# A mixture-of-experts block on one core: the dispatch that turns the router's scores into row tables is rewritten

## The chip, the cores and the metric

One core of one Trainium2 chip runs the whole block as a single program. The metric is the device time of one execution in microseconds. The kernel is written engine by engine by hand: SyncE (SP) issues most DMAs, GpSimd (POOL) small work and the indirect DMAs, ScalarE (ACT), VectorE (DVE) and TensorE (PE) the rest, and semaphores order them. Each engine runs its own list strictly in the order in which the code is written.

## The reference

```python
x = x + experts_by_token_id(layernorm(x), ids, ctx)        # 4 experts, weights = ctx[e]
x = x + ffn0(layernorm(x), ...)                            # 32 routed experts + 2 shared units
x = x + attention(layernorm(x), ctx, mask)
x = x + ffn1(layernorm(x), ...)                            # 8 routed experts + 1 shared unit
# ffn0, for each of the 1024 tokens (256 features):
scores = sigmoid(xf @ gate_w.T)                            # 32 experts in 8 groups of 4
group_scores = scores.reshape(-1, 8, 4).max(-1)
_, gidx = top_k(group_scores, 4)                           # the 4 best groups
_, idx = top_k(masked, 6)                                  # 6 best experts inside them
w = take(scores, idx); w = w / w.sum(-1) * 2.5
y = sum over the 6 chosen experts of w * (silu(x w11) * (x w33)) w22
shared = silu(xf @ sw1.T) * (xf @ sw3.T) @ sw2.T           # hidden width 256 = 2 units of 128
```

## The kernel before, in words

The 1024 tokens are 8 tiles of 128 rows, in two halves h of 4 tiles. `x` stays in SBUF. Most products are made as three fp32r matmuls (`split_product`: high times high, high times low, low times high); ACT rounds the high part, DVE or POOL subtracts to get the low part.

**First block.** 16 groups g of `hidden(g)`, silu (ACT), `masked(g)` (DVE, two instructions), rounding (`round_a`, ACT), `split_a` (POOL) and `down_a(g)` (PE). Inside it, for the shared units of ffn0, ACT rounds the weights (`round_gate_up`, `round_down`) and DVE makes their low parts (`rest_gate_up`, `rest_down`, lines 917 and 922). At g = 9 PE transposes the first half's sums (`turn_sums(1, 0)`), which ACT copies out of PSUM in `evac_y` (line 580) after its rounding for group 11.

**Norm and routing.** For each half: add the sums to x, `moments`, `inverse_std` on POOL, norm (lines 585 and 905), `turn_norm` transposes, ACT copies hT and rounds it, PE makes 32 logits per token (`logits`, line 1599), ACT loads its sigmoid table and writes `scores` (line 691), DVE runs `route_groups`, `route_experts` and `choose`: maxima of eight and their indices, the indices compared with an iota, and sums of the matches in `sel`, the 0/1 matrix of 1024 tokens by 32 experts. PE also makes the shared units: `gate_up(0, g, ...)` for four groups and `down_shared(h, ...)`.

**Dispatch.** The 6144 (token, choice) pairs are sorted by expert into 48 packs of 128 rows, with ones-and-triangle matmuls over `sel`: count per expert (`cnt_row`), rank (`place()`: `key`, the eight largest in `slot8`, the pack number `slot_d` and the row in the pack `slot_m`). `table(t)`, once for each of the 8 tiles, writes one-hot matrices: `at_col` (pack), `at_row` (row in the pack, one instruction for each of the 6 choices) and `col_code` (two codes times `at_col`, one of them by ACT: `code_q`); `table_part(t)` on PE multiplies them, so that PSUM holds for each pack row which token row it takes. `fills`, `item_values` and `item_places` make from the counts the 79 items (an expert and a pack each) and their addresses. `table_rows` writes `row_from` and `row_to` (lines 1193 to 1201).

**Items.** POOL gathers the 48 packs of normed rows from HBM (`gather`, line 522, eight buffers) and scatters the finished packs (line 529). PE transposes pack rows (`turn_rows`, line 1739), and for each item makes the up products (line 1756), a transpose (1764) and the down product (1770, fp32, 256 columns, two instructions). SP writes zeros into `y_pack` in four pieces (`zero_packs`, line 399), and DVE adds each item's result into it. Behind the items come the read-back of the scattered rows, attention and ffn1, which the diff does not touch.

## Time and profile before

| | |
|---|---|
| median of 3 runs | 415.26 us (415.23 to 417.31) |
| profiled execution | 416.15 us, its span 414.4 us |
| busy: PE, DVE, ACT, POOL | 337.5, 271.9, 173.6, 171.9 us of the span |
| first block | to about 65 us |
| norm, routing, shared units | about 65 to 93 us |
| ranks and tables, until the row numbers stand | about 93 to 115 us |
| first gathers and first items | about 115 to 135 us |
| items | about 135 to 262 us |
| read-back, attention, ffn1 | about 262 to 414 us |

The span runs from the first to the last instruction; 1.75 us of the profiled execution lie around it. A row of the timeline gives an instruction's start and its duration; on PE, DVE and ACT the next instruction can begin before the one ahead has ended, so that the pitch from start to start is what a queue of them costs. In brackets stands how long the engine was idle before the instruction, and for what.

### The profile page before, as it was taken

What the parts mean: (1) busy time and instruction counts of PE and PEld (TensorE: products, weight loads), DVE (VectorE), ACT (ScalarE), POOL (GpSimd) and SP (SyncE); (2) the same over time, 40 slices, a digit from 0 to 9 for tenths busy, and PEclk for the clock granted to TensorE, in tenths of its full rate; (3) what the DMA queues carried; (4) which work ended last, traced back from release to release, by engine and by line L of the source; (5) the groups of instructions that cost most, each with busy time, mean ns of one, the idle gap of its engine ahead of it and who ended that gap; (6) DMA issues with size and microseconds to landing.
All of it is one profiled execution on the core that took longest, in us unless ns stands there. A gap on an engine that the chain in (4) does not pass through costs nothing.

```text
span 414.4 us, 6166 instructions
## 1 busy us (share of the span) xinstructions
PE 337.5 (81%) x1607; PEld 269.6 (65%) x1607; DVE 271.9 (66%) x802; ACT 173.6 (42%) x407; POOL 171.9 (41%) x197
## 2 busy tenths in 40 slices
PE   7898789694468999999799999102699997999995
PEld 6687677483256788887578787001477785888773
DVE  4999784759961566555468786569848646556463
ACT  4546454523312556555344333003166653443332
POOL 5346561413166555617776657302203131342231
PEclk9999999777565999999999999655669996999999
DMA  7994010450359622203322222599002124656603
GB/s 241 426 421 171 1 53 0 122 235 0 127 171 348 205 78 85 82 28 102 103 101 92 87 80 89 176 399 376 1 0 78 20 39 97 138 106 102 106 5 102
DMA packets 25920, 53.77 MB, mean 130 GB/s; under 512 B 2720, under 2 KB 18976, under 8 KB 24864
## 3 DMA queue, kind: packets, MB, share of 16 engines
q1 hardware_dynamic: 21280, 40.81, 31.0%
q0 software_dynamic: 4608, 12.59, 9.1%
q8 instruction: 14, 0.23, 0.2%
q14 instruction: 18, 0.15, 0.1%
HBM read 38.58 MB, written 8.52 MB: 114 GB/s over the span
## 4 chain that ended last, share of the span: by engine, by line
PE 41%; DVE 12%; DMA 12%; issue 5%; POOL 4%; ACT 4%; SPq 2%; DVEq 0%; ACTq 0%; POOLq 0%
PE ps L1756 14%; PE ps L1770 7%; PE ps L1488 4%; DMA ctx_sb<-ctx_dram 4%; DMA coef<-coef_dram 4%; PE ps L1490 4%; PE ps L1489 4%; DMA xg<-hn_dram,row_from 3%; PE ps L1739 2%; PE ps L1764 2%; DVE at_row L1183 2%; SPq L422 2%; POOL xg L522 2%; POOL ye_dram L529 2%; PE ps L1807 1%
## 5 line engine op out<-in xcount | busy, mean ns | idle before, releaser
L487 POOL TENSOR_TENSOR act_lo<-act,act_hi 128x512 fp32r<-128x512 f32 x38 | 52.2, 1385 | 99.6 <-ACT act_hi L625 68.3
L1756 PE MATMUL ps<-wx,xs 128*128 x316 | 84.5, 391 | 3.2 <-ACT xs L778 2.1
L1756 PEld LDWEIGHTS ps<-wx,xs 128*128 128x128 f32 x316 | 57.7, 195 | 10.9 <-issue 4.8
L522 POOL DMA_INDIRECT xg<-hn_dram,row_from x48 | 45.8, 955 | 33.3 <-PE ps L1739 20.2
L529 POOL DMA_INDIRECT ye_dram<-y_pack,row_to x48 | 46.8, 975 | 29.5 <-DVE y_pack L1330 18.7
L1312 DVE COPY actT_e<-ps 128x128 f32<-128x128 f32 x79 | 22.9, 290 | 40.4 <-PE ps L1764 39.4
L1770 PE MATMUL ps<-wx,actT_e 128*128 x158 | 48.2, 388 | 0.0
L1330 DVE SCALAR_TENSOR_TENSOR y_pack<-ps,in_item,y_pack 128x256 f32 x79 | 38.1, 483 | 11.3 <-issue 4.8
L1520 PE MATMUL ps<-ident,hn 128*128 128x128 f32 x64 | 13.6, 320 | 33.9 <-DVE hn L905 31.4
L1488 PE MATMUL ps<-hT_hi,w_hi 128*128 128x512 f32 x88 | 36.5, 414 | 3.8 <-DVE prod L949 3.1
L785 ACT ACTIVATE sil_e<-ps 128x128 f32<-128x128 f32 x79 | 21.8, 276 | 39.7 <-PE ps L1756 39.7
L1489 PE MATMUL ps<-hT_lo,w_hi 128*128 128x512 f32 x88 | 35.3, 401 | 0.0
L1490 PE MATMUL ps<-hT_hi,w_lo 128*128 128x512 f32 x88 | 35.3, 401 | 0.0
L778 ACT ACTIVATE xs<-xgT 128x256 f32 x79 | 32.3, 409 | 6.3 <-issue 4.3
L1520 PEld LDWEIGHTS ps<-ident,hn 128*128 128x128 f32 x64 | 7.5, 155 | 40.3 <-issue 30.6
L771 ACT ACTIVATE xgT<-ps 128x256 f32<-128x256 f32 x48 | 18.4, 383 | 35.5 <-PE ps L1739 35.5
L585 ACT ACTIVATE hn<-x,shift,rstd 128x256 f32<-128x256 f32 x16 | 9.5, 598 | 45.0 <-POOL shift L479 45.0
L1770 PEld LDWEIGHTS ps<-wx,actT_e 128*128 128x128 f32 x158 | 24.0, 192 | 6.1 <-issue 0.4
L949 DVE TENSOR_TENSOR prod<-sil,ps 128x512 f32<-128x512 f32 x32 | 21.8, 681 | 7.3 <-ACT sil L611 6.5
L1319 DVE TENSOR_TENSOR act_e<-sil_e,ps 128x128 f32<-128x128 f32 x79 | 22.0, 279 | 5.7 <-ACT sil_e L785 5.4
L474 POOL TENSOR_SCALAR veps<-meanvar 128x2 f32<-128x2 f32 x16 | 3.8, 240 | 52.6 <-DVE meanvar L900 52.2
L1739 PE MATMUL ps<-ident,xg 128*128 128x128 f32 x96 | 19.3, 283 | 6.8 <-DMA xg<-hn_dram,row_from 6.8
(217 smaller groups left out, 726.4 us busy)
## 6 DMA issues: line engine op xcount, KB each, us to landing
wx<-wx_dram SPq DMA_DIRECT2D x8, 1536.0 KB, 14.5
y_in<-ye_dram SPq DMA_DIRECT2D x4, 1536.0 KB, 12.0
w_raw<-w_dram SPq DMA_DIRECT2D x11, 384.0 KB, 5.8
coef<-coef_dram SPq DMA_DIRECT2D x7, 512.0 KB, 8.7
y_pack<-zeros SPq DMA_DIRECT2D x1, 2560.0 KB, 19.1
y_pack<-zeros SPq DMA_DIRECT2D x1, 2048.0 KB, 9.3
x<-x_dram SPq DMA_DIRECT2D x4, 256.0 KB, 3.8
ctxT_a<-ctxT_dram SPq DMA_DIRECT2D x4, 256.0 KB, 6.3
```

The source lines that it names most:

```text
L487: pool.tensor_tensor(act_lo[:, s, h, :], act[:, b, :], act_hi[:, s, h, :].bitcast(F32), ALU.subtract).then_inc(act_lo_done[j], 1)
L522: pool.indirect_dma_start(out=xg[:, c % NG, :], out_offset=None, in_=hn_dram, in_offset=bass.IndirectOffsetOnAxis(ap=row_from[:, c:c + 1], ...
L529: pool.indirect_dma_start(out=ye_dram, out_offset=bass.IndirectOffsetOnAxis(ap=row_to[:, c:c + 1], axis=0), in_=y_pack[:, D * c:D * c + D] ...
L778: a.activation(xs[:, i % 2, :], xgT[:, bass.ds(at, D)], ACT.Copy).then_inc(xs_done, 1)
L1312: v.tensor_copy(actT_e[:, i % 2, :], ps[:, 4 + i % 2, 0:P]).then_inc(actT_done, 1)
L1330: v.scalar_tensor_tensor(y_pack[:, bass.ds(at, D)], ps[:, 6 + i % 2, 0:D], in_item[:, i:i + 1], y_pack[:, bass.ds(at, D)], ALU.mult, ALU.a ...
L1488: pe.matmul(dst, w_h, m_h, start=start, stop=False)
L1489: pe.matmul(dst, w_h, m_l, start=False, stop=False)
L1490: return pe.matmul(dst, w_l, m_h, start=False, stop=stop)
L1739: mm = pe.transpose(ps[:, c % 2, P * k:P * k + P], xg[:, c % NG, P * k:P * k + P], ident[:, :])
L1756: mm = pe.matmul(ps[:, 2 + i % 2, 0:2 * P], xs[:, i % 2, P * c:P * c + P], wx[:, bass.ds(w_at[i] + 2 * P * c, 2 * P)], start=(c == 0), sto ...
L1770: pe.matmul(ps[:, 6 + i % 2, 0:D], actT_e[:, i % 2, :], wx[:, bass.ds(w_at[i] + GU, D)], start=True, stop=True).then_inc(dn_done, 1)
```

## The change: what it does

**Choices.** `max_index`, the comparisons with an iota and the sums go. In their place `match_replace` overwrites the found maxima by a marker (4.0), and one comparison with the marker gives the groups that are out, then `sel`. Two small memsets pad the list of maxima. `choose`, `where` and the tables `iota_b`, `iota_ek` go; `weigh` compares `key` with `slot8` itself.

```python
-                for t in range(TH):
-                    v.wait_ge(route[0], at + 1 + t)
-                    v.max_index(top_i[:, TH * h + t, :], top_v[:, TH * h + t, :],
-                                s_cand[:, TH * h + t, :]).then_inc(route[0], 1)
-                v.tensor_copy(top_b[:, r, :], top_i[:, r, :]).then_inc(route[0], 1)
-                v.tensor_reduce(w_sum[:, r], top_v[:, r, 0:K0], AX_X, ALU.add).then_inc(route[0], 1)
...
-                v.tensor_tensor(pick[:, :, :, :], iota_ek[:, :, :].unsqueeze(1).to_broadcast(four),
-                                top_b[:, r, 0:K0].unsqueeze(2).to_broadcast(four), ALU.is_equal).then_inc(pick_done, 1)
-                    v.tensor_reduce(sel[:, r, :], pick[:, :, :, :], AX_X, ALU.add).then_inc(sel_done, 1)
+                v.memset(top_v[:, r, K0:8], LEAST).then_inc(route[0], 1)
+                v.wait_ge(route[0], at + TH + 1)
+                for t in range(TH * h, TH * h + TH):
+                    v.match_replace(out=s_left[:, t, :], in_to_replace=top_v[:, t, :], in_values=s_cand[:, t, :],
+                                    imm_value=TAKEN).then_inc(route[0], 1)
+                v.wait_ge(route[0], at + 2 * TH + 1)
+                v.tensor_scalar(sel[:, r, :], s_left[:, r, 0:NE], TAKEN, None, ALU.is_equal).then_inc(sel_done, 1)
```

**Tables.** Eight calls of `table` become three, for tiles 0 to 3, 4 and 5, 6 and 7. The choice k is now the innermost dimension of all tables, everything is bf16, and `table_part` reads its operands with a step of 6 elements (12 bytes).

```python
+        TABLES = [(0, 4), (4, 6), (6, 8)]
...
-                for k in range(K0):
-                    row = v.tensor_scalar(at_row[:, K0 * t + k, :], iota_b[:, :], slot_m[:, t, k:k + 1], None, ALU.is_equal)
+                v.tensor_tensor(at_row[:, t0:t1, :, :], iota_k[:, 1:P + 1, :].unsqueeze(1).to_broadcast(rows),
+                                slot_m[:, t0:t1, :].unsqueeze(2).to_broadcast(rows), ALU.is_equal).then_inc(code_step, 1)
...
+                for t in range(t0, t1):
+                    for k in range(K0):
+                        mm = pe.matmul(ps[:, 2, 256:256 + 2 * PACKS].rearrange("p (a c) -> p a c", a=2),
+                                       at_row[:, t, :, k], col_code[:, t, :, :, k],
```

`iota_k` (774 bf16 elements) is made by DVE between the blocks, behind a wait for the first block's last `down_a`.

**Shared units.** The second product is one fp32 matmul on `act_sh` and the raw weights; `round_down`/`rest_down` of ffn0, the rounding on ACT and the POOL products (line 511) and low parts of the shared units go. `times_up_shared` is one DVE instruction per group.

```python
-                        mm = split_product(y_bank(t // 2, h)[:, place:place + D], act_hi[:, u, h, at:at + P],
-                                           act_lo[:, u, h, at:at + P], w_hi[:, u, GU:WC], w_lo[:, u, GU:WC],
-                                           u == 0, u == SH[0] - 1)
+                        mm = pe.matmul(y_bank(t // 2, h)[:, place:place + D], act_sh[:, 2 * h + u, at:at + P],
+                                       w_raw[:, u, GU:WC], start=(u == 0), stop=(u == SH[0] - 1))
```

**Orders.** On ACT, `norm_odd(1, 2)` moves ahead of the second silu. On SP the third and fourth piece of zeros change places, and the bigger one (20 packs, 2.5 MB) now waits for the row numbers alone. PE and ACT run two packs ahead of the items instead of three:

```python
-            sp.wait_ge(act_lo_done[1], 4)
+            sp.wait_ge(act_done[1], 4)
             zero_packs(0)
             zero_packs(1)
+            sp.wait_ge(rows_done, 2)
+            zero_packs(3)
             sp.wait_ge(y_turned[2], NP)
-            sp.wait_ge(rows_done, 2)
             zero_packs(2)
-            zero_packs(3)
...
             for i in range(ITEMS):
-                if i + 3 < PACKS:
-                    turn_rows(i + 3)
+                if i + 2 < PACKS:
+                    turn_rows(i + 2)
```

DVE behind the first block, before: the choices of half 0 (`gmax`, `top_v`) stand ahead of the sums and moments (L886, L897) of the second half.

```order
L1073 TENSOR_TENSOR s_cand<-s_in,gmax 128x128
L886 TENSOR_TENSOR x<-x,ps 128x512
L931 TENSOR_TENSOR act<-sil,ps 128x512
L897 BN_STATS stats<-x 128x6 x2
L900 BN_AGGR meanvar<-stats 128x2 x2
L886 TENSOR_TENSOR x<-x,ps 128x512
L897 BN_STATS stats<-x 128x6 x2
L900 BN_AGGR meanvar<-stats 128x2 x2
L931 TENSOR_TENSOR act<-sil,ps 128x512
L905 TENSOR_SCALAR hn<-x,meanvar,rstd 128x256 x2
```

The same place now:

```order
L869 BN_STATS stats<-x 128x6 x2
L872 BN_AGGR meanvar<-stats 128x2 x2
L1016 TENSOR_REDUCE g_max<-scores 128x4x8
L1020 MAX top_v<-g_max 128x8 x4
L1022 MEMSET top_v 128x4x4
L1025 MATCH_REPLACE g_left<-top_v,g_max 128x12 x4
L1028 TENSOR_SCALAR g_out<-g_left 128x32
L1032 TENSOR_TENSOR s_cand<-scores,g_out 128x4x32
L877 TENSOR_SCALAR hn<-x,meanvar,rstd 128x256 x2
```

The moments come first, the choices behind them, and the products of the shared units (L931 before) have moved behind the experts' choice.

DVE at the tables, before: two of the eight tables.

```order
L1180 TENSOR_TENSOR at_col<-iota_f,slot_d 128x288
L1183 TENSOR_SCALAR at_row<-iota_b,slot_m 128x128 x6
L1186 TENSOR_TENSOR col_code<-at_col,pick_f 128x6x48
L1124 SCALAR_TENSOR_TENSOR fill_a<-ps,halfway 32x4
L1127 TENSOR_SCALAR fill<-fill_a 32x4
```

Now, with the product of a shared group between two tables:

```order
L1130 TENSOR_TENSOR at_col<-iota_k,slot_d 128x1152
L1132 TENSOR_TENSOR at_row<-iota_k,slot_m 128x3072
L1135 TENSOR_TENSOR col_code<-at_col,pick_b 128x4x288
L1072 SCALAR_TENSOR_TENSOR fill_a<-ps,halfway 32x4
L1075 TENSOR_SCALAR fill<-fill_a 32x4
L1077 TENSOR_TENSOR items_row<-fill 32x128
L1225 TENSOR_TENSOR act_sh<-sil,ps 128x512
L1130 TENSOR_TENSOR at_col<-iota_k,slot_d 128x576
L1132 TENSOR_TENSOR at_row<-iota_k,slot_m 128x1536
L1135 TENSOR_TENSOR col_code<-at_col,pick_b 128x2x288
```

PE from the last shared gate/up group on, now (before, half 0's down products stood ahead of the counts, and nothing but `fills`' two small matmuls between tables 0 and 1):

```order
L1591 MATMUL ps<-w_raw,act_sh 128x256 x4
L1677 MATMUL ps<-col_code,at_row 128x96 x24
L1687 MATMUL ps<-items_row,tri 32x2
L1688 MATMUL ps<-items_row,tri 32x2
L1591 MATMUL ps<-w_raw,act_sh 128x256 x4
L1677 MATMUL ps<-col_code,at_row 128x96 x12
L1693 MATMUL ps<-spread,ones_f 128x320
L1677 MATMUL ps<-col_code,at_row 128x96 x12
L1591 MATMUL ps<-w_raw,act_sh 128x256 x8
```

The down products of half 0 now lie between the table products, and those of half 1 stay behind the last of them.

## Rows read from the trace of the kernel before

**Rows 1.** Chain that ended last, routing to first items: start us, us, what

```profile
79.58 3.62 PE ps L1599 x16
...
95.94 0.46 DVE at_col L1180
...
113.74 0.65 PE ps L1713 x6
...
115.11 0.20 DVE row_from L1201
...
116.22 1.23 POOL xg L522
...
120.26 7.67 DMA xg<-hn_dram,row_from
...
128.66 1.71 PE ps L1756 x4
```

**Rows 2.** Timeline of DVE, choices of half 1 and ranks

```profile
83.55 0.29 DVE L1044 TENSOR_REDUCE gmax<-scores 128x32 f32<-128x128 f32 x1 [0.73 <-ACT scores L691]
...
86.89 0.18 DVE L1084 FIND_INDEX8 top_i<-top_v,s_cand 128x8 uint32<-128x32 f32 x1
...
87.37 0.18 DVE L1084 FIND_INDEX8 top_i<-top_v,s_cand 128x8 uint32<-128x32 f32 x1
...
87.88 0.56 DVE L1097 TENSOR_TENSOR pick<-iota_ek,top_b 128x768 bf16<-128x768 bf16 x1
88.47 0.95 DVE L1101 TENSOR_REDUCE sel<-pick 128x128 bf16<-128x768 bf16 x1
...
92.88 0.42 DVE L1106 SCALAR_TENSOR_TENSOR key<-ps,sel 128x256 f32<-128x256 f32 x1 [0.95 <-PE ps L1696]
...
94.22 1.22 DVE L1113 TENSOR_SCALAR slot_a<-slot 128x48 f32<-128x48 f32 x1
```

**Rows 3.** Timeline of DVE, one undisturbed table and the next

```profile
106.02 1.05 DVE L1183 TENSOR_SCALAR at_row<-iota_b,slot_m 128x128 bf16<-128x128 bf16 x6
...
107.36 0.44 DVE L1180 TENSOR_TENSOR at_col<-iota_f,slot_d 128x288 bf16<-128x288 f32 x1
107.73 2.07 DVE L1183 TENSOR_SCALAR at_row<-iota_b,slot_m 128x128 bf16<-128x128 bf16 x6
```

**Rows 4.** Timeline of POOL at the same place

```profile
107.26 1.68 POOL L487 TENSOR_TENSOR act_lo<-act,act_hi 128x512 fp32r<-128x512 f32 x1 [7.46 <-ACT act_hi L748]
```

**Rows 5.** Timeline of PE: first of 12 gate/up matmuls, and what follows them

```profile
88.29 0.55 PE L1488 MATMUL ps<-hT_hi,w_hi 128*128 128x512 f32 x1
...
91.26 0.35 PE L1686 MATMUL ps<-ones,sel 128*32 128x2 bf16 x8
```

**Rows 6.** Windows of 2 us; behind POOL's share the granted clock

```profile
78.00:80.00 2.00, 0.82 (x4) 0.59 (x5) 0.60 (x5) 1.55 (x4) 0.51 (x1) 0.59 0.64 231
...
98.00:100.00 2.00, 0.50 (x8) 0.26 (x6) 1.98 (x5) 0.53 (x1) 1.73 (x1) 0.71 0.00 0
```

**Rows 7.** Timelines of DVE and PE in the first block

```profile
42.82 1.51 DVE L922 TENSOR_TENSOR w_lo<-w_raw,w_hi 128x256 fp32r<-128x256 f32 x1
...
48.66 1.09 PE L1504 MATMUL ps<-ident,yT 128*128 128x128 f32 x8 [2.42 <-ACT yT L580]
```

**Rows 8.** DMA issues: KB each (where equal), median us from issue to landing

```profile
y_pack<-zeros SPq DMA_DIRECT2D x1, 2560.0 KB, 19.1
...
xg<-hn_dram,row_from POOLq DMA_INDIRECT x48, 2.8
```

**Rows 9.** Timeline of PE, the wait for the last gathered pack

```profile
207.62 0.44 PE L1739 MATMUL ps<-ident,xg 128*128 128x128 f32 x2 [0.75 <-DMA xg<-hn_dram,row_from]
```

**Rows 10.** Chain that ended last, full-clock down pair and two items behind the gathers

```profile
159.69 0.43 PE ps L1770 x2
...
209.49 0.86 PE ps L1756 x4
210.90 0.86 PE ps L1756 x4
```

More of the change, by code:

```diff
@@ L185, in block_kernel @@
         act = sb("act", [P, 2, HW])
+        with ExitStack() as tables:
+            iota_k = sb("iota_k", [P, P + 1, K0], BF16, of=tables)
+            at_col = sb("at_col", [P, TH, PACKS, K0], BF16, of=tables)
         act_hi = sb("act_hi", [P, 2, 2, HW], F32R)
+        with ExitStack() as shared:
+            act_sh = sb("act_sh", [P, 2 * U[0], HW], of=shared)
         with ExitStack() as setup:
@@ L283, in block_kernel @@
         wx_loaded = sem("wx_loaded")
-        pick_done, sel_done, count_done, cnt_done, rank_done = (sem(n) for n in ("pick", "sel", "count", "cnt", "rank"))
+        sel_done, count_done, cnt_done, rank_done = (sem(n) for n in ("sel", "count", "cnt", "rank"))
         slot_step, code_step, code_q_done = sem("slot_step"), sem("code_step"), sem("code_q")
@@ L1090, in choose @@
[L1090 to L1101 removed]
+                for t in range(TH * h, TH * h + TH):
+                    v.max(top_v[:, t, :], g_max[:, t, 0:GROUPS]).then_inc(route[0], 1)
@@ new lines, in route_groups @@
+                v.wait_ge(route[0], at + 1 + TH)
+                v.memset(top_v[:, r, TOP_GROUPS:8], LEAST).then_inc(route[0], 1)
+                v.wait_ge(route[0], at + 2 + TH)
+                for t in range(TH * h, TH * h + TH):
+                    v.match_replace(out=g_left[:, t, :], in_to_replace=top_v[:, t, :], in_values=g_max[:, t, :],
+                                    imm_value=TAKEN).then_inc(route[0], 1)
+                v.wait_ge(route[0], at + 2 + 2 * TH)
+                v.tensor_scalar(g_out[:, r, :], g_left[:, r, 0:GROUPS], TAKEN, -2.0, ALU.is_lt,
+                                ALU.mult).then_inc(route[0], 1)
@@ L1286, in _ @@
             route_experts(0)
+            times_up_shared(0, 0, 0)
+            times_up_shared(1, 1, 1)
             turned_lo(1, 1)
-            choose(0)
             route_groups(1)
             route_experts(1)
-            choose(1)
             v.wait_ge(count_done, 1)
             v.tensor_copy(cnt_row[:, :], ps[0:NE, 3, 0:1].to_broadcast([NE, P])).then_inc(cnt_done, 1)
+            times_up_shared(2, 0, 0)
             place()
-            for t in range(NT):
-                table(t)
-                if t == 0:
-                    fills()
-                if t == 2:
-                    item_values()
+            table(0)
+            fills()
+            times_up_shared(3, 1, 0)
+            table(1)
+            item_values()
+            table(2)
             table_rows()
-            where()
             item_places()
@@ L1668, in _ @@
             logits(0)
+            turn_sums(1, 1)
             pe.wait_ge(wgu_lo[0], 1)
             pe.wait_ge(lo_done, SPLIT[1] + 2)
-            gate_up(0, 0, 0, 0, 0, before=None, between=lambda: turn_sums(1, 1))
+            gate_up(0, 0, 0, 0, 0, before=None)
             pe.wait_ge(wgu_lo[0], 2)
@@ L1729, in _ @@
                       start=True, stop=True).then_inc(item_sums, 1)
-            for t in range(3, NT):
-                table_part(t)
+            table_part(2)
             down_shared(1, range(TH))
```

289 lines of the change are left out of this document (118 added, 171 removed).

## The prediction, made before the changed kernel was run

> **What bounds the kernel now.** I read the chain that ended last first, then the timelines of DVE, PE and POOL from 40 to 135 us, then the granted clock in windows of 2 us. The stretch that the diff rewrites is one long serial chain. From the first table to the last, the chain stands on DVE: at 95.94 us with `at_col` of table 0, at 113.74 us with the last six table matmuls, at 115.11 us with `row_from`; only then can POOL gather, at 116.22 us, and the steady work of the items begins with the second item's up products at 128.66 us [rows 1]. DVE has no gap in it, PE waits. Behind that start the items are paced by PE and by POOL's queue, and nothing there depends on the absolute time, so what the start gains reaches the end.
>
> **Step A, the first block.** DVE is busy throughout here and PE stalls once: 2.42 us until ACT has copied `yT` [rows 7], which stands on ACT behind the rounding for group 11, which waits for DVE's `masked(11)`. The two `rest_down` go from DVE ahead of it; one took 1.51 us, pitch 1.43, where a 256-wide subtraction needs about 0.35: POOL's `act_lo` ran beside it [rows 7]. Not all 2.9 us come back, since the next masked product meets the same POOL instruction; I walk the queue and get `masked(11)` about 2 us earlier, and 0.3 us more from `iota_b` and `iota_ek`. PE's stall is the cap, with that 0.3. **A = 2.3 us** (0 to 2.7). ACT's two `round_down` were not on this path; silu and rounding wait for DVE anyway.
>
> **Step B, up to the first table.** Worked with A set aside, on the old time axis.
> - The moments now stand ahead of the choices on DVE, and the norm ahead of the second silu on ACT, so the limit becomes PE's second gate/up group, now about 75.1 us, as `turn_sums(1, 1)` (0.85 us) stands ahead of the first group and must wait for `yT`. Eight transposes follow, and hT is copied from about 76.05 instead of 78.44 us: 2.4 us.
> - The logits of half 1 took 3.62 us [rows 1], at the lower clock: the granted clock was 0.59 in the window at 78 us [rows 6], after PE had done little for some four us. With one gap of about 1.2 us in its place I expect 2.4 GHz and 1.8 us; then ACT's copies and table load (3.4 us behind the first copy) end last, and scores are there near 79.8 instead of 83.5 us: 1.3 us more.
> - The choices of half 1 ran from 83.55 to 89.42 us, 5.87 us [rows 2]. A found-index pair has a pitch of 0.16 us [rows 2]. The changed list is one reduction (0.3), eight `max` (0.7), eight `match_replace`, two memsets (0.25 together), three small operations (0.8). `match_replace` is in no row; its neighbour is the index pair, which also loads eight values and scans the same row. From below 0.16 us, from above twice that (0.32). I take 0.16: 3.35 us in all, 2.5 us less; at the upper end 1.3 us less gained. The memset's price, too, I take from small DVE instructions.
> - From `sel` to `key`: 89.42 to 92.88 us, 3.46 us [rows 2], as PE still had half 0's down products and a gate/up group ahead of the counts. Twelve gate/up matmuls took 3.0 us [rows 5]. Now the group starts by 79.8 and is done at 82.5, before `sel` at 83.15, and only count, copy and rank matmul are left, 1.3 us. 2.15 us. The product of group 2 (0.68 us) on DVE lies beside the rank matmul.
> - `place()` took 3.06 us, with `slot_a` at 1.22 us [rows 2] against 0.2 for its like: POOL's `act_lo` ran then. That POOL work goes: 1.05 us.
> **B = 9.5 us**: the first table starts at 86.4 instead of 95.94.
>
> **Step C, the tables.** One undisturbed table cost 1.34 us from `at_row` to the next `at_col`, and 0.37 for that: 1.71 [rows 3]. Eight make 13.7 us. Two of the eight stretched, as the second shown here to 2.07 us [rows 3], right while POOL's `act_lo` ran at 107.26 [rows 4], which costs about 1 us each; fills and item values are 1.8 us.
> The new instructions are not in the trace, but `pick` is their like: bf16, the second operand repeated over a middle dimension, six choices innermost. 768 elements took 0.56 us, while the sum over the same 768 took 0.95 [rows 2]. The difference is what half the cycles cost, so 0.52 ns an element and 0.08 fixed in a queue. 3072 elements make 1.66 us, 1152 make 0.67, 1536 and 576 make 0.86 and 0.37. Table 0: 3.0, tables 1 and 2: 1.6 each, 6.2 us. With fills and item values (1.85) and group 3's product (0.68) DVE is done at 95.1. From below it cannot be faster than that; from above, at one element per cycle, 8448 elements at 0.5 ns more are 4.5 us more.
> POOL's instructions beside the tables are gone, so no blocked `at_row`. PE must keep up: gate/up of group 3 ends at 87.4, half of half 0's down products (0.43 us each at 2.4 GHz [rows 10]) at 89.1, 24 table matmuls of 0.053 at 90.8, the other half at 92.7, twelve more at 93.4, the value matmul at 94.2, the last twelve from 95.1 to 95.8. It waits for DVE each time, by 0.4 us at the least. Then five small instructions as before: `row_from` ends at 96.7 instead of 115.3. **C = 9.1 us**, so 18.6 with B.
> The Trainium skill speaks against this layout. SBUF — State Buffer, section "Door 1: The DMA port swizzle", says that accesses reach full speed only with at least two hits on a 16-byte line, and PE now takes every sixth bf16, so hardly more than one per line. By that rule the table matmuls cost more than 0.053 us; at four times the price C would be 2.8 us and the forecast 398. No row here has PE read with a step, so no trace of before bears on it.
>
> **Step D, the first items.** From `row_from` at 115.3 to 128.66 are 13.35 us. A gather comes back in 2.8 us in the median [rows 8], but the fourth took 7.67 us [rows 1], as by then two big pieces of zeros were on the same DMA engines, the one of 2.5 MB landing 19.1 us behind its issue [rows 8]. Now 2.5 MB are issued with the row numbers, ahead of gather 0. So gather 0 lands at +0.9+7.6 = 8.5, gather 1 at 9.75, the first item's up products (half clock, 1.7) end at 11.8, and the second's start at 12.2. **D = 1.1 us.** The registers are loaded by then. From below, all gathers behind all zeros: +22, so -9; from above, 3 us landings: second item at +7.5, so +6.
>
> **Step E, the gather queue.** In the late gathers POOL alternates gather and scatter, and PE waits for pack 47 until 207.62 us [rows 9]. That queue starts from the 32nd result and is not moved. With two packs of lead PE has one item more behind it when pack 47 comes, and an item costs 1.41 us there [rows 10]. **E = 1.4 us** (0 to 1.5).
>
> **The sum.** 2.3 + 9.5 + 9.1 + 1.1 + 1.4 = 23.4 us. The span of 414.4 becomes 391.0; with the 1.75 us around it the profiled 416.15 becomes 392.75. The median of the runs is 0.9 lower than that execution, so 391.9: I say 392. DVE's cast of `iota_k` (about 0.85 us) and two memsets are hidden, as DVE waits there from 66 to 69 us for `turn_sums`; without that cover they would cost 1 us. The extra sum in `choice_weights` (0.2 us) lies beside the last scatters.
>
> **The rivals.**
> - **PE's clock stays low through the tables.** At 98 us it fell after some three us of little work [rows 6]. At 1.2 GHz group 3 takes 5.2 us, each pair of fp32 halves 0.86: PE then ends last, and `row_from` stands at 103.9, 7 us later: 399. For it: PE waits on every table. Against: no wait above 1 us. The same result, a late PE, would follow from strided reads at four times the price: 0.21 us for each of 48 matmuls, 6.3 us on the path, 398. Chance 0.22 for the two.
> - **DVE does not run the tables at two elements per cycle:** 4.5 to 5 us more, 397. Against it is `pick`, the same pattern. 0.08.
> - **The zeros starve the gathers**, and the second item starts 3 to 9 us later than I say: 395 to 401. For it: 2.5 MB now stand ahead of gather 0. 0.12.
> - **The gathers come through before the zeros do**: 3 us landings, 387. 0.10.
> - **Slower than before:** strided reads cost PE so much that all 48 table matmuls lie on the path. It decides from 23.4/48 = 0.49 us extra per matmul, ten times the pitch now. At 0.6 us extra it would be 421. 0.01. That the change does nothing (0.01) would need DVE not to be on the path, and the chain speaks against it.
>
> The forecast itself has 0.46, within 389.5 to 395. The range 387 to 400 leaves out the worst of the starved gathers and what is faster still. The measurement tells 0.5% (2 us) from no change: faster 0.98, same 0.01, slower 0.01.
>
> **What would show it.** A: PE's wait for `yT` under 0.5 us. B: `sel` of half 1 within 3.4 us of its scores, the first table 11 to 12 us earlier in all, no half clock at the logits. C: `at_row` of 3072 in 1.75 us; table matmuls with a pitch of 0.05 to 0.06 us; `row_from` near 94. D: 12 us from there to the second item's up products. E: one item between pack 47 and its use fewer. Wrong it would be by a granted clock of 0.5 at the tables, table matmuls above 0.1 us, or gathers over 8 us.

## The result, and the profile after

| | before | after |
|---|---|---|
| median of the timed runs, us | 415.25 (4 runs, 414.43 to 417.31) | 399.51 (4 runs, 398.25 to 402.96) |
| ratio, 95% interval | | 0.9629 [0.9564, 0.9693] |
| profiled execution, its span, us | 416.15, 414.4 | 398.83, 397.1 |
| mean granted clock of PE | 0.891 | 0.935 |
| first `at_col` begins, us | 95.94 | 84.91 |
| `row_from` ends, us | 115.30 | 98.53 |
| second item's up products begin (timeline), us | 128.45 | 111.88 |
| last scatter issued, us | 263.32 | 244.13 |

The change makes the kernel 15.7 us faster by the medians, 17.3 us by the spans of the profiled executions, where 23.4 us were forecast for the span. Timed again in a later comparison it took 399.44 us (396.36 to 402.55) against 416.67, ratio 0.9632 [0.9581, 0.9683]; two of these six runs count as slow, and the four fast ones have a median of 398.88.

The chain that ended last, after the change, in the stretch of [rows 1] (start us, us, what):

```profile
73.99 1.08 ACT hT L587 x2
...
77.42 0.29 ACT scores L682
...
81.25 0.24 DVE sel L1049
...
82.89 0.43 DVE key L1054
...
84.91 0.76 DVE at_col L1130
85.67 1.67 DVE at_row L1132
87.34 0.68 DVE col_code L1135
...
88.16 3.36 PE ps L1677 x24
...
91.64 1.92 PE ps L1591 x8
93.57 1.59 PE ps L1677 x12
95.16 0.73 PE ps L1693 x2
95.89 1.72 PE ps L1677 x12
...
98.33 0.20 DVE row_from L1150
...
99.45 8.32 DMA xg<-hn_dram,row_from
```

Before, this stretch of the chain stood on DVE from the first table to the last [rows 1]. Now it leaves DVE at 88 us and stands on PE until the last table product: 24 table matmuls in 3.36 us, so 0.14 us each where 0.053 was forecast, then the down products of two token tiles (x8, since each fp32 product is two instructions), then twelve table matmuls in 1.59 us, the value product, and the last twelve in 1.72 us. From the second table on DVE, which was to be the bound, waits for PE instead. Timeline of DVE (start us, us, line, what; in brackets the wait before it and what ended it):

```profile
85.59 1.75 DVE L1132 TENSOR_TENSOR at_row<-iota_k,slot_m 128x3072 bf16<-128x3072 bf16 x1
...
97.63 0.21 DVE L1142 COPY code_q<-ps 128x48 f32<-128x48 f32 x1 [2.99 <-PE ps L1677]
```

`at_row` of four token tiles took 1.75 us (pitch 1.67), as worked out from `pick` in [rows 2]; all nine table instructions did. The last copy waited 2.99 us for PE's products.

The choices, same engine (the answer to the found-index pairs of [rows 2]):

```profile
78.60 0.09 DVE L1025 MATCH_VALUE_LOAD g_left<-top_v,g_max 128x8 f32 x1
78.68 0.15 DVE L1025 MATCH_REPLACE8 g_left<-top_v,g_max 128x12 f32<-128x12 f32 x1
78.75 0.08 DVE L1025 MATCH_VALUE_LOAD g_left<-top_v,g_max 128x8 f32 x1
...
80.47 0.09 DVE L1046 MATCH_VALUE_LOAD s_left<-top_v,s_cand 128x8 f32 x1
80.55 0.18 DVE L1046 MATCH_REPLACE8 s_left<-top_v,s_cand 128x34 f32<-128x34 f32 x1
80.65 0.08 DVE L1046 MATCH_VALUE_LOAD s_left<-top_v,s_cand 128x8 f32 x1
```

A `match_replace` is a load and a replacement, with a pitch of 0.15 us over 12 values and 0.17 over 34: the lower bound of the prediction was near. And in the first block PE's wait for `yT`, 2.42 us in [rows 7], is 0.31:

```profile
46.31 1.09 PE L1452 MATMUL ps<-ident,yT 128*128 128x128 f32 x8 [0.31 <-ACT yT L571]
```

The two large transfers of zeros (KB each, us to landing; in [rows 8] the larger took 19.1). The larger is issued with the row numbers, ahead of the first gather at 99.45 us; the smaller waits for the shared units' products and is issued at 102.2 us, when two gathers are out:

```profile
y_pack<-zeros SPq DMA_DIRECT2D x1, 2560.0 KB, 12.5
y_pack<-zeros SPq DMA_DIRECT2D x1, 2176.0 KB, 19.8
```

### The profile page after: what moved, and what is told of

Its sections match the earlier page's. It is cut to its first block, busy times and chain, and to the rows that moved or that the text cites. A ratio compares the mean times of both kernels' runs of the same rounds, so it can differ in the third digit from the quotient of the medians.

```text
span 397.1 us, 6032 instructions
## 1 busy us (share of the span) xinstructions
PE 331.0 (83%) x1595; PEld 264.8 (67%) x1595; DVE 256.0 (64%) x722; ACT 170.9 (43%) x394; POOL 164.3 (41%) x191
## 4 chain that ended last, share of the span: by engine, by line
PE 43%; DVE 16%; DMA 16%; POOL 7%; ACT 7%; issue 6%; SPq 2%; DVEq 1%; ACTq 0%; POOLq 0%
PE ps L1720 14%; PE ps L1734 6%; DMA coef<-coef_dram 4%; DMA ctx_sb<-ctx_dram 4%; PE ps L1436 4%; DMA xg<-hn_dram,row_from 4%; PE ps L1438 4%; PE ps L1437 4%; POOL ye_dram L520 3%; PE ps L1703 2%; DMA w_raw<-w_dram 2%; SPq L427 2%; PE ps L1728 2%; DVE prod L921 2%; PE ps L1677 2%
## 5 line engine op out<-in xcount | busy, mean ns | idle before, releaser
L1720 PE MATMUL ps<-wx,xs 128*128 x316 | 83.5, 387 | 0.9 <-DVE act_e L1267 0.4
L492 POOL TENSOR_TENSOR act_lo<-act,act_hi 128x512 fp32r<-128x512 f32 x34 | 47.2, 1402 | 81.4 <-ACT act_hi L616 60.8
```

The lines of the kernel that those rows point to most:

```text
L492: pool.tensor_tensor(act_lo[:, s, h, :], act[:, b, :], act_hi[:, s, h, :].bitcast(F32), ALU.subtract).then_inc(act_lo_done[j], 1)
L1720: mm = pe.matmul(ps[:, 2 + i % 2, 0:2 * P], xs[:, i % 2, P * c:P * c + P], wx[:, bass.ds(w_at[i] + 2 * P * c, 2 * P)], start=(c == 0), sto ...
```

## The experiments

Eleven edited kernels were run, and the changed kernel once more. All of them share the code behind the last scatter, and the time of this code varies by itself: from the issue of the last scatter to the end of the span it took 151.1 us before, 153.0 in the first trace after, and 148.6 to 153.5 in the twelve that follow. So a single time says little, and I compare stretches of the traces. The kernels were timed in groups, each beside the kernel before, whose median was 414.23 us beside e1, e2, e5 and e8, 413.27 beside e11, e12, e4 and e6, and 416.67 beside after_again, e3, e13 and e14, for 415.25 in the first comparison; a time of one group can't be compared with a time of another to better than these differences. e1_steps (403.29 us, one run) is left out of the table, as its extra matmuls stand in the stretch of the tables. The marks of all runs, in us; the third column is the stretch of the tables, the fifth that from `row_from` to the last scatter:

| kernel | first `at_col` | to the end of `row_from` | second item after `row_from` | `row_from` to last scatter | median time (runs) |
|---|---|---|---|---|---|
| before | 95.94 | 19.36 | 13.15 | 148.0 | 415.25 (4) |
| after | 84.91 | 13.62 | 13.35 | 145.6 | 399.51 (4) |
| after_again | 84.85 | 13.62 | 13.07 | 145.8 | 398.88 (4) |
| e2_zeros_late | 84.82 | 13.62 | 6.8 | 143.2 | 394.37 (4) |
| e5_down_late | 86.22 | 12.57 | 11.6 | 143.7 | 395.48 (4) |
| e8_pairs | 84.93 | 15.44 | 13.3 | 145.7 | 399.15 (1) |
| e11_col_pairs | 85.42 | 10.87 | 13.2 | 145.7 | 393.83 (4) |
| e12_zeros_parts | 88.45 | 15.20 | 6.8 | 138.7 | 392.41 (5) |
| e4_rest_down | 86.96 | 13.62 | 13.5 | 146.0 | 396.87 (1) |
| e6_zeros_before | 84.76 | 13.61 | 11.6 | 145.1 | 394.52 (1) |
| e3_lead3 | 86.30 | 13.61 | 14.1 | 147.4 | 398.58 (1) |
| e13_all | 84.66 | 11.28 | 10.7 | 141.7 | 390.96 (6) |
| e14_rows_first | 88.09 | 10.03 | 11.5 | 142.3 | 391.12 (6) |

**The price of a step in PE's operands.** My theory was that the table matmuls are dear because their operands are read with a step of six elements, above all the weights.

e1_steps, the changed kernel with 48 more matmuls, six forms of eight, ahead of the value matmul:

```
+            for steps in [(1, 1), (2, 2), (6, 1), (1, 6), (6, 6), (8, 8)]:
+                for i in range(8):
+                    pe.matmul(*mm16(i, *steps), start=True, stop=True)
```

> The changed kernel with 48 matmuls more on PE, between the second table product (L1677 x12) and the value matmul; nothing reads their results, and the rest is as it was. All are 128x128 bf16 weights by 96 bf16 columns, eight of each form, taken from the filled part of at_row: element step of the weights and of the moving operand (1,1), (2,2), (6,1), (1,6), (6,6), (8,8), in this order. My theory: the table matmuls cost 0.14 us instead of 0.053 because the reads of operands whose elements lie 12 bytes apart are slow, and the weights (128 columns) are the dearer part: (1,1) 0.05 to 0.06 us each, (6,1) and (6,6) 0.13 to 0.14, (1,6) between 0.06 and 0.11, (2,2) 0.05 to 0.08, (8,8) like (6,6) or a little more. Rival: the price lies in what is the same in all forms (96 columns over two rows of PSUM, the change of weights at each matmul); then all six forms cost 0.13 to 0.14. The time of the kernel is longer by about 5 us and says nothing.

Timeline of PE, one row for each form in that order (start us, us from the first's start to the last's end):

```profile
97.00 0.52 PE L1701 MATMUL ps<-at_row 128*128 128x96 bf16 x8
...
97.36 0.51 PE L1701 MATMUL ps<-at_row 128*128 128x96 bf16 x8
...
97.71 0.54 PE L1701 MATMUL ps<-at_row 128*128 128x96 bf16 x8
...
98.08 1.20 PE L1701 MATMUL ps<-at_row 128*128 128x96 bf16 x8
...
99.10 1.26 PE L1701 MATMUL ps<-at_row 128*128 128x96 bf16 x8
...
100.17 1.60 PE L1701 MATMUL ps<-at_row 128*128 128x96 bf16 x8
```

Read from start to start. Packed, eight take 0.36 us (0.045 each). A step of two elements in both costs nothing (0.35). A step of six in the weights alone costs next to nothing (0.37). A step of six in the moving operand alone costs 1.02 us (0.128 each), and in both 1.07 (0.134). With a step of eight the last row lasts longer still (0.18 each, from the first start to the last). The clock was 1.00 throughout. So the price is the step, against the rival, but it is the moving operand's, not the weights'. That half of my theory fell. TensorE's clock does not set this price: in the kernel with late down products below the granted clock was 0.50 from 90 to 100 us, and twelve table matmuls there took 1.77 us, against 1.75 in the changed kernel at 1.00.

e8_pairs, `at_row` by pairs of choices, so that the weights step over two elements:

```
-        at_row = sb("at_row", [P, NT, P, K0], BF16, of=dispatch)
+        at_row = sb("at_row", [P, NT, K0 // 2, P, 2], BF16, of=dispatch)
...
-                                       at_row[:, t, :, k], col_code[:, t, :, :, k],
+                                       at_row[:, t, k // 2, :, k % 2], col_code[:, t, :, :, k],
```

> The changed kernel with at_row laid out by pairs of choices (token tile, pair, row, choice in the pair), so that PE's weights step over 2 elements (4 bytes) instead of 6 (12 bytes); col_code, the moving operand, still steps over 6. My theory: the price of a table matmul lies mostly in the step of its weights: 0.14 us falls to 0.06 to 0.10, and a table of four tiles (24 matmuls) to 1.5 to 2.4 us from 3.36; DVE's at_row keeps 1.75 us for 3072 elements if pairs are enough for its 16-bit rate, or takes up to 3.3 us if they aren't; row_from ends 1 to 3 us earlier in the first case and 0 to 2 later in the second. Rival: it is the moving operand's step, and PE's 3.36 us stay.

Timelines of PE and DVE:

```profile
88.69 3.29 PE L1679 MATMUL ps<-col_code,at_row 128*128 128x96 bf16 x24 [0.93 <-DVE col_code L1137]
```

```profile
85.61 2.27 DVE L1132 TENSOR_TENSOR at_row<-iota_k,slot_m 128x3072 bf16<-128x3072 bf16 x1
```

PE gains nothing (3.29 for 3.36 us), as the six forms say, and DVE loses half a microsecond on 3072 elements. `row_from` ends 1.8 us later, but only 0.5 of that belongs to the edit, as it stands at the end of the first table's matmuls: behind them the granted clock fell (0.57 from 92 to 96 us), and the down products took 3.46 us for 1.99. For PE the rival was right.

e11_col_pairs, the same for the moving operand:

```
-            at_col = sb("at_col", [P, TH, PACKS, K0], BF16, of=tables)
+            at_col = sb("at_col", [P, TH, K0 // 2, PACKS, 2], BF16, of=tables)
...
-            col_code = sb("col_code", [P, NT, 2, PACKS, K0], BF16, of=dispatch)
+            col_code = sb("col_code", [P, NT, K0 // 2, 2, PACKS, 2], BF16, of=dispatch)
...
-                                       at_row[:, t, :, k], col_code[:, t, :, :, k],
+                                       at_row[:, t, :, k], col_code[:, t, k // 2, :, :, k % 2],
```

> The changed kernel with at_col and col_code laid out by pairs of choices, so that the moving operand of the table matmuls steps over 2 elements (4 bytes) instead of 6; at_row, their weights, keeps its step of 6. By the run with the six forms the moving operand's step makes the price (0.129 us against 0.043 to 0.047), so 24 table matmuls should take 1.1 to 1.4 us instead of 3.36, DVE's column tables about 1.3 times 0.76 us (as at_row did by pairs), some 0.7 us more in all, and row_from should end 1.0 to 2.5 us earlier than 98.53; time 397 to 399. Rival: the price isn't the step but the row at_row and col_code stand in together (both read at once); then 24 take over 3 us again, and the kernel is 0.5 to 1 us slower than 399.5.

Timelines of PE and of DVE:

```profile
88.82 1.30 PE L1683 MATMUL ps<-col_code,at_row 128*128 128x96 bf16 x24 [0.58 <-DVE col_code L1139]
```

```profile
85.42 0.92 DVE L1132 TENSOR_TENSOR at_col<-iota_k,slot_d 128x1152 bf16<-128x1152 bf16 x1
...
95.40 0.21 DVE L1148 COPY code_q<-ps 128x48 f32<-128x48 f32 x1 [0.92 <-PE ps L1683]
```

24 table matmuls take 1.30 us, DVE is the bound again (its wait for the last product fell from 2.99 to 0.92 us), and the tables take 10.87 us instead of 13.62: 2.75 us won. The time, 393.83 us, ratio to before 0.9529 [0.9485, 0.9573], fell by more than the 397 to 399 expected; 2.1 us of it stand at the last scatter, the rest lies in the part behind it, and the kernel before, too, was 2.0 us faster in this comparison.

**Down products on the chain.**

```
-            down_shared(0, range(2))
             pe.wait_ge(slot_step, 1)
             table_part(0)
...
-            down_shared(0, range(2, TH))
             table_part(1)
...
             table_part(2)
+            down_shared(0, range(TH))
             down_shared(1, range(TH))
```

> The changed kernel with all down products of the shared units behind the last table product on PE (two calls of down_shared(0) moved). My theory: the chain before row_from runs through PE, so the 1.92 us of L1591 between the first and second table product come off it, less what the second or third table then waits for DVE: row_from ends 1.0 to 1.9 us earlier, and the kernel takes 0.5 to 1.9 us less: 397.6 to 399. Rival: DVE bounds it, row_from ends within 0.3 us of before, and the time stays at 399.5.

The tables took 12.57 instead of 13.62 us, 1.05 won, as expected, although the clock fell: PE, with nothing to do ahead of the first table, was busy for 0.53 us of the window from 88 to 90, and the granted clock was 0.50 in each window from 90 to 100 us. (`row_from` itself ended at 98.79, not earlier than 98.53, since in this trace the clock had also fallen at 66 to 70 us and the first table came 1.3 us late.) But another 1.9 us came behind `row_from`, unexpected. Windows of 2 us of PE, first of the changed kernel, then of this one (length, busy, instructions, granted clock, DMA share, GB/s):

```profile
104.00:106.00 2.00, 0.00 (x0) 1.00 0.99 250
...
108.00:110.00 2.00, 1.59 (x5) 0.50 1.06 352
110.00:112.00 2.00, 2.00 (x7) 0.50 1.09 352
```

```profile
104.00:106.00 2.00, 2.00 (x10) 1.00 1.00 261
...
108.00:110.00 2.00, 1.35 (x8) 1.00 1.05 349
110.00:112.00 2.00, 2.00 (x12) 1.00 1.08 355
```

The down products now fill the time in which the first gathers are under way. In the changed kernel PE had stood idle for 5.59 us there, and the first items ran at 1.2 GHz; here it stood for 1.68, and they ran at 2.4 GHz. The kernel took 395.48 us, ratio 0.9554 [0.9515, 0.9592], less than the 397.6 to 399 expected.

**The zeros and the first gathers.** Three kernels differ from the changed one only in when SP queues the zeros of packs 11 to 47.

e6_zeros_before has the order of before:

```
-            sp.wait_ge(rows_done, 2)
-            zero_packs(3)
             sp.wait_ge(y_turned[2], NP)
+            sp.wait_ge(rows_done, 2)
             zero_packs(2)
+            zero_packs(3)
```

> The changed kernel with the two large transfers of zeros queued as before: packs 11 to 27 first, packs 28 to 47 behind them, both after the shared units' products and row_to. My theory: it is the amount of zeros in flight, not their order, that slows the first gathers: the first gather lands 5 to 9 us after its issue, and the second item's up products begin within 1.5 us of 111.88. Rival: the order matters, since the wait for the shared units' products at 101 leaves the queue free at first; then the first gather lands in 3 to 4 us, and the second item begins 3 us or more earlier.

Timeline of PE at the first gathered packs:

```profile
102.40 0.44 PE L1703 MATMUL ps<-ident,xg 128*128 128x128 f32 x2 [1.50 <-DMA xg<-hn_dram,row_from]
106.38 0.69 PE L1703 MATMUL ps<-ident,xg 128*128 128x128 f32 x2 [3.54 <-DMA xg<-hn_dram,row_from]
```

Neither theory has it whole. The first gather comes in 3 us, ahead of the zeros, as the rival said; the second waits behind them, so that the second item begins 1.9 us earlier than in the changed kernel, not 3; and of that 0.5 us is left at the last scatter (145.1 against 145.6 us). So the new order of the zeros cost about half a microsecond, by one trace (two traces of the changed kernel differ by 0.2 there).

e2_zeros_late keeps both transfers back:

```
-            sp.wait_ge(rows_done, 2)
-            zero_packs(3)
             sp.wait_ge(y_turned[2], NP)
+            sp.wait_ge(xg_turned, 3)
             zero_packs(2)
+            sp.wait_ge(xg_turned, 8)
+            zero_packs(3)
```

> The changed kernel, with the zeros of packs 11 to 27 queued after the third gathered pack is transposed, and those of packs 28 to 47 after the eighth. My theory: the first gathers land late (8.3 us after their issue) because 4.7 MB of zeros fill the 16 DMA engines just then; without them the gathers land in about 3 us, the second item's up products begin about 7 to 8 us after row_from instead of 13.35, the clock doesn't fall to .50 at 106 to 112, and the kernel takes 4 to 7 us less than 399.5: 393 to 396. Rival 1: the first gathers are slow by themselves (descriptors that GpSimd writes, cold queue), and land 7 to 8 us after their issue again: no gain, 399 to 400. Rival 2: the gathers come early, but the zeros are then late for y_pack at pack 11 or the later gathers collide with them, and the gain is given back: 398 to 401.

```profile
102.44 0.44 PE L1704 MATMUL ps<-ident,xg 128*128 128x128 f32 x2 [1.47 <-DMA xg<-hn_dram,row_from]
...
107.91 0.44 PE L1704 MATMUL ps<-ident,xg 128*128 128x128 f32 x2 [1.48 <-DMA xg<-hn_dram,row_from]
```

The first gather landed 3.1 us after its issue, the granted clock stayed at 1.00, and the second item began 6.8 us after `row_from` instead of 13.35. This is what the theory says. But the last scatter came only 2.5 us earlier: the zeros met the later gathers (7.1 us was the median of the first 19), as the second rival said. 394.37 us, ratio 0.955 [0.949, 0.9611].

e12_zeros_parts spreads them:

```
-        ZERO = [0, 4, 11, 28, PACKS]
+        ZERO = [0, 4, 11, 15, 19, 23, 27, 31, 35, 39, 43, PACKS]
...
-            sp.wait_ge(rows_done, 2)
-            zero_packs(3)
             sp.wait_ge(y_turned[2], NP)
-            zero_packs(2)
+            for q in range(2, len(ZERO) - 1):
+                sp.wait_ge(xg_turned, ZERO[q] - 8)
+                zero_packs(q)
```

> The changed kernel with the zeros of packs 11 to 47 in nine transfers of four or five packs, each queued when the gathered packs transposed are eight short of the first of them. My theory: with the zeros late in two large transfers (the run before) the first gathers landed in 3.1 us but 7.1 us was the median for the first 19, and the second product waited again; in small parts the zeros take no more than a share of the 16 engines at any time, the gathers land in 3 us throughout, and the last scatter is issued 3 to 7 us earlier than in the changed kernel (242.86): time 392 to 396. Rival: what holds the items up later isn't the DMA share but the order of gathers and scatters on GpSimd (1.25 us for each), so that all that is won at the start is given back: last scatter less than 1.5 us earlier, 398 to 400.

DMA issues from 100 to 130 us:

```profile
y_pack<-zeros SPq DMA_DIRECT2D x3, 512.0 KB, 4.0
xg<-hn_dram,row_from POOLq DMA_INDIRECT x21, 2.9
```

The gathers now land in 2.9 us in the median while zeros are under way, and from `row_from` to the last scatter it is 138.7 us, 6.9 less. The expected 3 to 7 us are there, but the profiled execution hides them, because the clock fell long before, and again on the way: the first table came at 88.45 us, and the tables took 15.20 us for 13.62, as the down products between them took 3.57 us for 1.99 while the clock was low at 94 to 98 us. Windows of PE:

```profile
66.00:68.00 2.00, 1.58 (x11) 0.91 0.00 0
68.00:70.00 2.00, 2.00 (x6) 0.50 0.00 0
```

The code ahead is that of the changed kernel, and so is what PE did: it was busy for 1.07 us of the window from 64 to 66, for 1.09 in the changed kernel, and for 1.58 of the next, for 1.56. The changed kernel's trace shows a clock of 1.00 in all of them, and yet the clock fell to its lower level there in 4 of the 13 traces with the new code (e3, e5, e12, e14), in which the first table came 1.3 to 3.5 us late. The other four timed runs of this kernel lie at 392.25 to 392.94, the profiled one at 397.63. I take this fall for a part of the changed kernel's spread of 396.4 to 403 us; what decides it stays open.

**The terms A and E.** e4_rest_down puts the rounding of the second weights back into the first block:

```
                 if g == 6:
                     round_gate_up(0, 0, 0, False)
+                    round_down(0, 0, 0, False)
...
                 if g == 9:
                     rest_gate_up(0, 1, 1)
+                    rest_down(0, 1, 1)
```

(and the same at groups 8 and 7).

> The changed kernel with the rounding of the second weights of units 0 and 1 of the routed layer back in the first block (two pairs of instructions on ScalarE, two on VectorE). If the saving of the first block was this spare work, the first product of the next block (the sums of yT) starts again 2.0 to 2.7 us later, 48.4 to 49.0, with a wait of 2 us or more for yT, and row_from ends that much later. Rival: the wait came from the other edits, and the start stays within 0.5 us of 46.31.

```profile
48.36 1.09 PE L1456 MATMUL ps<-ident,yT 128*128 128x128 f32 x8 [2.44 <-ACT yT L571]
```

The stall is back, 2.44 us where [rows 7] has 2.42, and the first table and `row_from` come 2.05 us later. Its one time, 396.87 us, is nevertheless below the changed kernel's median: the part behind the scatters took 148.6 us here, the shortest of all. This is why a single time was not to be used.

e3_lead3 transposes three packs ahead of the items again:

```
+            turn_rows(2)
             sparse_up(0)
             for i in range(ITEMS):
-                if i + 2 < PACKS:
-                    turn_rows(i + 2)
+                if i + 3 < PACKS:
+                    turn_rows(i + 3)
```

(with ScalarE's copies moved likewise).

> The changed kernel with three packs transposed ahead of the items again instead of two. My theory: the gathers are queued on GpSimd behind the turning of packs, so one pack more of lead takes the wait for the last gathers away where it stood; the last scatter is issued 1.0 to 2.0 us later than 242.86 if the shorter lead was what gained 1.45 us, since each scatter then waits behind one gather more. Rival: the lead makes no difference now that the zeros set the start: within 0.5 us of 242.86.

From `row_from` to the last scatter it took 147.4 us instead of 145.6, so the shorter lead gains 1.8 us: 0.7 at the start (the second item comes 14.1 us after `row_from`, as a third pack is turned ahead of it) and 1.1 behind. Timeline of PE at the last gathered pack, here and in the changed kernel:

```profile
191.67 0.44 PE L1705 MATMUL ps<-ident,xg 128*128 128x128 f32 x2 [0.90 <-DMA xg<-hn_dram,row_from]
189.88 0.44 PE L1703 MATMUL ps<-ident,xg 128*128 128x128 f32 x2 [0.70 <-DMA xg<-hn_dram,row_from]
```

From there to the last scatter it is 55.6 us here and 54.25 in the changed kernel; before it was 55.7 (207.62 in [rows 9] to 263.32). That is the one item of difference that step E named. The figure of 242.86 in this and other expectations is that of the last scatter but one; the last is at 244.13.

**Again, and together.** after_again:

> The changed kernel once more, unchanged, beside the next three on one chip. The part of the span behind the last scatter took 153.0 us in its first trace (from 244.13) and 148.6 to 153.5 us in the others, all with the same code there. My theory: that part varies from run to run in its transfers, and the first times were taken high in it; the time is 396 to 400, and the last scatter is issued within 0.5 us of 242.86. Rival: the long end belongs to this kernel; then it stays at 398.5 to 401.

The last scatter stands at 244.26 us for 244.13, and the part behind it took 150.3 us in this trace for 153.0. But the median stayed, 398.9 us. So the 153.0 were high in the spread, and the median was not; the ranges of theory and rival overlap there, so the time does not decide between them.

e13_all has the column tables by pairs, the late down products and the zeros in parts, all shown above:

> The changed kernel with three edits together: column tables by pairs of choices, the shared units' down products behind the last table product, and the zeros in nine small transfers. My theory: they add, as each acts on its own stretch: row_from ends at 95.5 to 96.3 where no clock fall comes before it (the pairs alone: 96.3), and from there to the landing of the last scatter's issue 138.7 us instead of 145.6, as in the run with small transfers; together 8 to 10 us less than the changed kernel on the same chip: 387 to 391. Rival: the gathers, and not the items, then set the pace, and no more than 7 us are won, as with the small transfers alone.

390.96 us, ratio to before 0.9413 [0.937, 0.9456]; the changed kernel beside it had 0.9632 [0.9581, 0.9683], so it is 7.9 us faster by the medians. The first edge of the forecast held (`row_from` ends at 95.94), the second did not: from there to the last scatter it took 141.7 us, 3 more than with the zeros in parts alone. The rival named the wrong cause for that, and its bound of 7 us was passed. Timeline of PE:

```profile
94.81 9.35 PE L1597 MATMUL ps<-w_raw,act_sh 128*128 128x256 f32 x32
104.00 0.60 PE L1707 MATMUL ps<-ident,xg 128*128 128x128 f32 x4
```

All down products (16, in 32 instructions) now stand between the last table and the first gathered pack, the first 4 us of them at 1.2 GHz, as the clock had fallen at 88 to 90 us behind a window in which PE did nothing, and PE comes to packs that have long landed: it begins at 104.00 without a wait, 8.1 us behind `row_from`, where with zeros in parts alone it was 4.0. The late down products helped while the gathers were slow; once these are quick, they are the next wait.

e14_rows_first also puts the item values behind `row_from` on DVE, and their matmul on PE behind the last table product and two tiles' down products (not shown):

```
             table(1)
-            item_values()
             table(2)
             table_rows()
+            item_values()
             item_places()
```

> The kernel with the three edits, and on VectorE the values of the items behind row_from instead of ahead of the last table, their product on PE behind the last table product. My theory: VectorE is the bound of the tables once PE's products are short, so row_from ends 1.0 to 1.7 us earlier, and the offsets that now come later are ready before the first gather lands (3.1 us after its issue): 0.5 to 1.7 us less than the kernel with three edits. Rival: the offsets come after the first gathered packs, and the first items begin as before or later: no gain, or up to 1 us more.

The tables took 10.03 us for 11.28, so the theory of that stretch held; but the first pack was turned 8.9 us behind `row_from` instead of 8.1, and the time is the same: 391.12 us, ratio 0.9386 [0.9338, 0.9435]. The rival's outcome came, though not by its cause: the offsets of the items were ready by 103.7 us, and PE was at its down products until it turned the first pack at 106.97. The pairs and the zeros in parts without the late down products would have been the next to try; that was not run.

## Why the prediction came out as it did

The forecast was 392.0 us, the result 399.5, inside the range of 387 to 400 at its upper end, and outside the 389.5 to 395 of the likeliest case. Faster was right. Of the 7.5 us missing, 6.1 are in the span; the rest is that the median was taken to lie 0.9 us below the profiled execution, as before, and lay 0.7 above it. By its steps, up to the last scatter, which the sum of 23.4 us was to reach unchanged:

| step | forecast, us | measured, us |
|---|---|---|
| A, first block | 2.3 | 2.35 (48.66 to 46.31) |
| B, up to the first table | 9.5 | 8.7 (95.94 to 84.91, less A) |
| C, tables | 9.1 | 5.7 (19.36 to 13.62) |
| D and E, items and gathers | 1.1 + 1.4 | 2.4 (148.0 to 145.6) |
| sum at the last scatter | 23.4 | 19.2 |
| behind it | 0 | -1.9 |

**A** held, mechanism and size, and e4 brought the stall back with 2.05 us; the 0.3 beside them were forecast for the smaller tables. **B** held in each part with small misses: scores 3.5 us earlier than before beside A (forecast 3.7), the logits in 1.97 us with a granted clock of 1.00, the choices in 3.75 us (3.35), from `sel` to `key` 1.4 us, `place` down to 2.0 us with no `act_lo` beside it. (B's terms add up to 9.4, not 9.5.)

**C failed at one term:** "24 table matmuls of 0.053" took 0.14 us each. The price was taken from PE's packed reads before, and the new layout reads every sixth element. DVE's half of the step, worked out from `pick`, was exact; but "it waits for DVE each time" was wrong: PE waited for DVE ahead of the first table alone, by 0.42 us, and from then on DVE waited for PE, 2.99 us at the end. This was 3.4 of the 4.2 us missing at the last scatter, and e11 wins back 2.75 of them by that edit alone, DVE's dearer pairs included. The prediction had this as a rival, 398 us, with strided reads at four times the price, and lumped it with the low clock at 0.22; the low clock had no part in it, as the granted clock was 1.00 until 96 us, and in after_again, where it was 1.00 throughout the tables, they took the same 13.62 us. It did come where the down products were moved away (e5, e13). The price of the rival with one element per cycle on DVE leaves `col_code` out: 10752 elements make 5.6 us, not 4.5; it did not come. The Trainium skill's sentence on lines of 16 bytes with at least two hits (SBUF — State Buffer, section "Door 1: The DMA port swizzle") pointed the right way. Here the trace agrees for the moving operand: 0.044 us with a step of 4 bytes in both operands, 0.128 with 12 in the moving one alone, 0.18 with 16 in both. For the weights it disagrees: 12 bytes cost nothing. The Trainium skill has a mechanism for this in TensorE: Matmul & The Clock Gate, section "Weight-path perf modes — Fast Weight Load (FWL) and DoubleRow": 128 weights of a type other than fp32 are loaded in four parallel chunks, packed or strided; the 0.046 us of the (6,1) form fits that.

**D** had the mechanism right, zeros ahead of the gathers, and its size wrong. The second item began 13.35 us after `row_from`, not 12.2, and by the same view it had been 13.15 before (the forecast reckoned from 13.35):

```profile
128.45 1.91 PE L1756 MATMUL ps<-wx,xs 128*128 x4
```

So D was nothing there. Of the 1.15 us missed, 0.7 stand at the first gather, which landed 8.3 us after its issue (7.6 forecast) and 9.2 after `row_from` (8.5); most of the rest is the first item's up products, at half clock as forecast, but 2.07 us where 1.7 were taken. e3, which has the lead of before, stands at 147.4 us at the last scatter for 148.0, so 0.6 us is what D and all else gave there. **E** held: 1.45 us less from the last gathered pack to the last scatter (forecast 1.4), and e3 takes 1.4 of them back; the shorter lead gave another 0.4 ahead of that pack. D and E together are 2.4 us at the last scatter, of 2.5 forecast, and that the sum fits so well is in part luck. The rival with gathers ahead of the zeros did not come, but e12 shows what it was worth: the second item at 6.8 us (7.5 in the rival), and 6.9 us at the last scatter, where it was given 5.

**Behind the last scatter** the prediction had nothing change. In the profiled executions 1.9 us were lost there, and two transfers were together 2.15 us longer (the last scatter's landing 4.50 us for 3.46, the last `coef` 9.47 for 8.36). Over all runs the same code takes 148.6 to 153.5 us, so one trace can't lay this to the change. What sets it was not tried.

## What to carry to other kernels

A layout that lets one engine work twice as fast is priced on the engine that reads it, too: here DVE's tables became 16-bit and dense, and the matmuls that read them cost 2.6 times as much until the moving operand's step was cut from six elements to two. When a chain gets shorter, ask which transfers now stand in front of its first load, and cut bulk transfers that nobody waits for into pieces bound to progress. And compare stretches between marks before totals: the end of this kernel varied by 5 us with the same code, more than most of these edits.

## What the runs showed of the hardware that was not expected

- A bf16 matmul of 128 x 128 weights and 96 columns follows its like at 0.045 us when packed; a step of 12 bytes in the moving operand makes it 0.128, one of 16 bytes in both 0.18, a step of 12 bytes in the weights 0.046.
- With a step of 12 bytes in both operands the granted clock hardly matters: twelve such matmuls took 1.75 us at a clock of 1.00 (after) and 1.77 at 0.50 (e5). With the moving operand by pairs twelve took 0.72 us at 1.00 (e11) and 1.13 at 0.50 (e13).
- On DVE, a comparison of 3072 bf16 whose first operand was read by pairs lying 12 bytes apart took 2.27 us instead of 1.75, and one of 1152 took 0.92 instead of 0.76; the multiplication of e11, whose first operand is dense, kept 0.75. These three suggest that the gaps between the pairs make the price, and not the short innermost row; this was not measured alone.
- The granted clock fell to 0.5 at 67 to 72 us in 4 of 13 traces, behind the same work at which it stayed at 1.00 in the other nine. It also fell at 78 to 82 us in two of these nine (e1, e11), where it stayed at 1.00 in the changed kernel's two traces; what decides it is open.
